# Shift rows made chunk by chunk in the token stage, and pairs of exponential tiles summed by the DMA queue

**Profile.** One profiled execution on the slowest core, in us unless ns is written; L12 is line 12 of the kernel. 1 busy time (PEld: TensorE's weight loads), 2 busy tenths in 40 slices (PEclk: granted clock), 3 DMA queues, 4 the chain that ended last, 5 costly groups with the idle time before them and its releaser, 6 DMA issues. The chain is left out here.

```text
span 2302.9 us, 51395 instructions
## 1 busy us (share of the span) xinstructions
PE 2076.9 (90%) x22252; PEld 892.5 (39%) x22252; DVE 1609.9 (70%) x1928; ACT 1415.6 (61%) x1691; POOL 225.4 (10%) x238
## 2 busy tenths in 40 slices
PE   6996999399999999999769898999669999999986
PEld 3443444134443444443334444444324334434332
DVE  4555544399999999999745333331359999999967
ACT  3222322199999999999632212121169999999935
POOL 2332222000000000000012120201000000000003
PEclk9998999699999999999979999999879999999998
DMA  5556432434044044031043101000152222243031
GB/s 164 201 193 205 146 110 92 123 76 96 14 107 107 12 98 107 27 83 48 30 137 109 55 19 55 19 19 19 56 122 62 69 58 49 48 123 70 11 119 73
DMA packets 158078, 191.89 MB, mean 83 GB/s; under 512 B 17577, under 2 KB 120241, under 8 KB 156818
## 3 DMA queue, kind: packets, MB, share of 16 engines
q1 hardware_dynamic: 157842, 188.50, 29.0%
HBM read 116.89 MB, written 71.50 MB: 82 GB/s over the span
## 5 line engine op out<-in xcount | busy, mean ns | idle before, releaser
L1015 ACT ACTIVATE att_pt<-att_sc 128x1024 f32<-128x1024 f32 (+1 forms) x1216 | 1097.8, 1043 | 30.5 <-PE att_sc L922 20.4
L1042 DVE TENSOR_TENSOR att_acc<-att_acc,att_pt 128x1024 f32<-128x1024 f32 (+3 forms) x816 | 893.7, 1155 | 16.2 <-ACT att_pt L1015 16.2
L918 PE MATMUL att_sc<-keys_ctx_q,keys_ctx_k 97*32 97x512 f16 x8192 | 548.3, 382 | 53.4 <-DMA keys_ctx_q<-M 47.7
L936 PE MATMUL att_po<-att_pt,keys_ctx_v 128*32 128x512 f32 x4096 | 529.1, 592 | 0.0
L918 PEld LDWEIGHTS att_sc<-keys_ctx_q,keys_ctx_k 97*32 97x32 f16 x8192 | 211.6, 96 | 499.6 <-issue 268.2
L936 PEld LDWEIGHTS att_po<-att_pt,keys_ctx_v 128*32 128x32 f32 x4096 | 123.5, 110 | 100.5 <-issue 0.6
L1042 DVE TENSOR_TENSOR att_acc<-att_pt 128x1024 f32<-128x1024 f32 (+1 forms) x96 | 108.9, 1175 | 74.5 <-ACT att_pt L1015 74.5
L947 PE MATMUL att_pden<-att_pt,const_ones 128*32 128x256 f32 x1600 | 125.1, 388 | 0.0
L1503 DVE TENSOR_TENSOR ffn_htl<-ffn_h,ffn_hth 128x512 f16<-128x512 f32 x64 | 48.5, 765 | 100.6 <-POOL ffn_hth L1434 100.6
L1508 DVE SCALAR_TENSOR_TENSOR ffn_tmp<-ffn_main,ffn_b 128x512 f32<-128x512 f32 x16 | 11.1, 691 | 130.1 <-PE ffn_main L163 130.1
L1370 ACT ACTIVATE ffn_h<-ffn_main,ffn_b 128x512 f32<-128x512 f32 x64 | 43.7, 687 | 91.9 <-PE ffn_main L163 84.1
(11 more groups left out here) (238 smaller groups left out, 2663.1 us busy)
## 6 DMA issues: line engine op xcount, KB each, us to landing
VC<-ctx_v SPq DMA_DIRECT2D x16, 1024.0 KB, 4.2
keys_ctx_v<-VC SPq DMA_DIRECT2D x16, 1024.0 KB, 8.1
keys_ctx_k<-KH SPq DMA_DIRECT2D x32, 384.0 KB, 9.6
KH<-ctx_kh SPq DMA_DIRECT2D x16, 512.0 KB, 3.0
KL<-ctx_kl SPq DMA_DIRECT2D x16, 512.0 KB, 4.1
keys_ctx_q<-QH SPq DMA_DIRECT2D x64, 128.0 KB, 9.7
ffn_w<-in_L_ffn_W_dram SPq DMA_DIRECT2D x8, 1024.0 KB, 5.8
keys_ctx_k<-KL SPq DMA_DIRECT2D x16, 384.0 KB, 9.3
```

Of the source, the lines that this page charges most:

```text
L918: mm = pe.matmul(sc[keys, 2 * (u % SLOTS) + h, cut:CH], seg.k[:, kt // TT, head, kt % TT * P + band * D:kt % TT * P + (band + 1) * D], seg ...
L936: mm = pe.matmul(po[part, cut:CH], seg.v[:, kt, part], exps(i)[:, h, cut:CH], start=first, stop=last, skip_group_check=True)
L1015: act.activation(exps(i)[:, 2 * pair:2 * pair + 2, cut:CH], sc[:, 2 * (u % SLOTS):2 * (u % SLOTS) + 2, cut:CH], ACT.Exp, scale=EXP_SCALE). ...
L1042: dve.tensor_tensor(a[:, heads, cut:CH], other[:, heads, cut:CH], p[:, heads, cut:CH], ALU.add).then_inc(add_done, 1)
```

**Old kernel.**

| what | us |
|---|---|
| time, median of 3 (2298.06 to 2305.44) | 2299.95 |
| the profiled execution's time | 2304.66 |
| span of the profile | 2302.9 |
| TensorE (matmul) busy, share of the span | 2076.9 (90%) |
| VectorE busy | 1609.9 (70%) |
| ScalarE busy | 1415.6 (61%) |
| GpSimd busy | 225.4 (10%) |

**Computes.**

```python
x = x + L0_xattn(layernorm(x), ctx)    # (causal self-attention + attention to ctx) @ Wp + bp
x = x + L0_ffn(layernorm(x))           # gelu feed-forward of expert 7, times its softmax probability
x = x + L1_xattn(layernorm(x), ctx)    # attention to ctx @ Wo + bo
x = x + L1_ffn(layernorm(x))           # int8-quantised product with rhs
# attention:
att = einsum('bhqd,bhkd->bhqk', q, k) / sqrt(D)
y = einsum('bhqk,bhkd->bhqd', softmax(att), v)
```

**Patch.** Shift rows for the first attention are computed per chunk inside the token stage: the norms' matmuls go between the value projections, and product, root, scaling and store follow each chunk. The separate stage before the first attention is gone, and the first context unit and first own unit are loaded during the token stage; the units go batch by batch. In the attentions, for three pairs of neighbouring steps of a context chunk (two in the last chunk before a causal unit and in the very last chunk), the GpSimd queue issues a DMA that adds the first exponential tile onto the second; VectorE adds the sum into its accumulator seven steps later. TensorE now sums one tile of sixteen (two in those last chunks), VectorE adds eleven times a chunk instead of twelve. The ring has five slots, plus two for each pair. The denominators' work comes at later steps, the high part moves from ScalarE to VectorE, and the loads for the quantised product reuse a segment's buffers and come at the last unit.

```diff
-PE_SUMS = (5, 9, 13)
+PE_SUMS, PE_SUMS_LAST = (11,), (10, 13)
+PAIR_LATER = 7
 HALVES = [slice(0, CH // 2), slice(CH // 2, CH)]
 HALF_LATER = 2
 PE_SUMS_CAUSAL = (3,)
-LAG_COPIED, LAG_TURNED, LAG_INVERTED, LAG_SPREAD = (1, 1), (1, 3), (2, 4), (3, 5)
-LAG_SCALED, LAG_WHOLE, LAG_HIGH, LAG_LOW = (4, 6), (5, 7), (10, 11), (11, 12)
-LAG_LOADED, LAG_LOADED_AHEAD, LAG_STORED = 2, 20, 13
+LAG_COPIED, LAG_SUMMED, LAG_TURNED, LAG_INVERTED, LAG_SPREAD = (1, 1, 1), (0, 2, 6), (1, 3, 9), (2, 3, 10), (3, 4, 11)
+LAG_SCALED, LAG_WHOLE, LAG_HIGH, LAG_LOW = (4, 4, 12), (5, 5, 13), (6, 6, 14), (7, 7, 15)
+LAG_LOADED, LAG_LOADED_AHEAD, LAG_STORED = 2, 38, 15
...
+                def store_rows(i):
+                    sp.wait_ge(rows_done, i + 1)
+                    for n in range(2):
+                        for g in range(HG):
+                            sp.dma_start(scr["M"][n][g, i // QC, :, i % QC * CH:(i % QC + 1) * CH], rows[g * D:g * D + HPG, n, :]).then_inc(rows_stored, 16)
+                def load_unit(seg, n, chunks):
+                    sp.wait_ge(stored, START + NST * chunks)
+                    sp.wait_ge(rows_stored, 16 * 2 * HG * chunks)
+                    seg.load_operands(sp, scr, n)
+                    seg.load_shifts(sp, n)
...
                     stores(i)
+                    store_rows(i)
+                    if QC - 1 <= i < QC - 1 + len(first_units):
+                        load_unit(*first_units[i - QC + 1], i + 1)
...
+                def norms(i, k):
+                    z = NORM_ORDER[k]
+                    pe.wait_ge(sq_done, START + i * 3 * CT + CT * (z + 1))
+                    if 3 * i + k >= 2:
+                        pe.wait_ge(norm_read, 3 * i + k - 1)
+                    for j in range(CT):
+                        mm = pe.matmul(norm[j * D:(j + 1) * D, (3 * i + k) % 2, :], const["headsum"][:], sq[:, z, j, :], start=True, stop=True)
+                    mm.then_inc(norm_done, 1)
...
+                        if (kind, j) == ("v", 0):
+                            norms(i, 0)
+                        if (kind, j) == ("v", 1):
+                            norms(i, 1)
+                            norms(i, 2)
...
+                def root_of_bounds(i):
+                    act.wait_ge(norm_read, 3 * i + 3)
+                    if i:
+                        act.wait_ge(rows_done, i)
+                    act.activation(root_b, prod, ACT.Sqrt).then_inc(root_done, 1)
...
+                            if j == 0:
+                                own_keys(i)
+                            elif j == 1:
+                                bounds(i, 0)
+                                bounds(i, 1)
+                            elif j == 3:
+                                dve.wait_ge(norm_read, 3 * i + 3)
+                                dve.tensor_reduce(top[:, :, i:i + 1], prod, AX.X, ALU.max).then_inc(own_max_done, 1)
...
+                    dve.tensor_scalar(prod[:, n, :], norm[:, (3 * i + n + 1) % 2, :], of_keys[:, i // QC:i // QC + 1], None, ALU.mult).then_inc(norm_read, 1)
+                def shifts(i):
+                    dve.wait_ge(root_done, i + 1)
+                    if i:
+                        dve.wait_ge(rows_stored, 16 * 2 * HG * i)
+                    dve.tensor_scalar(rows[:], root_b, -1.0 / SHIFT, -SHIFT_MAX, ALU.mult, ALU.max).then_inc(rows_done, 1)
...
-                    adder = "pe" if m in (PE_SUMS_CAUSAL if seg.causal else PE_SUMS) and len(kts) > 4 and cut == 0 else "dve"
+                    ahead = qc + 1 < QC or w + 1 < len(units) and not units[w + 1][0].causal
+                    joined = () if seg.causal else pairs if ahead else pairs_last
+                    direct_sums = PE_SUMS_CAUSAL if seg.causal else PE_SUMS if ahead else PE_SUMS_LAST
+                    adder = "pe" if m in direct_sums and len(kts) > 4 and cut == 0 else "dve"
+                    adder = "moved" if m in [a for a, _ in joined] else "late" if m in [b for _, b in joined] else adder
...
-        pt = s.sb("pt", [P, depth, HPG, CH], F32)
+        late_at = {t + PAIR_LATER: t for t in range(S) if steps[t][5] == "late"}
+        turn = {}
+        for t in range(S + PAIR_LATER):
+            if t < S and steps[t][5] == "dve":
+                turn[t] = len(turn) + 1
+            if t in late_at:
+                turn[late_at[t]] = len(turn) + 1
+        slot, before, holder, in_ring, pair_of, pair_use, pair_uses = [], [], {}, 0, {}, {}, [0] * len(pairs)
+        for t in range(S):
+            if steps[t][5] == "moved":
+                pair_of[t] = pair_of[t + 1] = sum(pair_uses) % len(pairs)
+                pair_uses[pair_of[t]] += 1
+                pair_use[t] = pair_use[t + 1] = pair_uses[pair_of[t]]
+            if steps[t][5] in ("moved", "late"):
+                k = depth + 2 * pair_of[t] + (steps[t][5] == "late")
+            else:
+                k, in_ring = in_ring % depth, in_ring + 1
...
+        own = depth + 2 * len(pairs) - len(spare)
+        pt = s.sb("pt", [P, own, HPG, CH], F32)
...
+        def lag(short, middle, long):
+            return lambda c: long if halved(c) else middle if c + 1 < NC and not unit(c).causal else short
...
-                def high_part(c):
-                    if not unit(c).final:
-                        return
-                    k = outs(c) - 1
-                    if with_self:
-                        act.wait_ge(y_full, k + 1)
-                    else:
-                        act.wait_ge(fin_done, c + 1)
-                    v = k // QC
-                    if k % QC == 0 and v >= len(stored):
-                        act.wait_ge(stored[v % len(stored)], 32 * (v // len(stored)))
-                    act.activation(yh[:, k % slots, :], t_out[:, k % slots, :], ACT.Copy).then_inc(yh_done, 1)
...
-                    if pair == 0 and i >= depth:
-                        before = i - depth
-                        act.wait_ge(pv_done, before + 1 + (HALF_LATER if steps[before][5] == "pe" else 0))
-                        if steps[before][5] != "pe":
-                            act.wait_ge(add_done, 2 * consumed(before))
+                    if pair == 0 and before[i] is not None:
+                        old = before[i]
+                        act.wait_ge(pv_done, old + 1 + (HALF_LATER if steps[old][5] == "pe" else 0))
+                        if steps[old][5] == "moved":
+                            act.wait_ge(paired[pair_of[old]], 16 * pair_use[old])
+                        elif steps[old][5] != "pe":
+                            act.wait_ge(add_done, 2 * consumed(old))
...
+            @block.gpsimd
+            def _(pool):
+                for t in range(S):
+                    if steps[t][5] == "late":
+                        pool.wait_ge(pv_done, t + 1)
+                        pool.dma_start(out=exps(t), in_=exps(t - 1), accum_op=ALU.add).then_inc(paired[pair_of[t]], 16)
...
+                    if steps[i][5] == "late":
+                        dve.wait_ge(paired[pair_of[i]], 16 * pair_use[i])
...
+                    dve.tensor_copy(yh[:, k % slots, :], t_out[:, k % slots, :]).then_inc(yh_done, 1)
...
+                    if i in late_at:
+                        add(late_at[i])
...
-            q2, kmax = s.sb("q2", [P, 2, B * T], F32), s.sb("kmax", [P, NX], F32)
             const["one_of"], const["below"] = s.sb("one_of", [P, P], BF16), s.sb("below", [P, P], BF16)
-            project_tokens(nc, io, scr, const, q2, kmax)
             segments = [Segment(s, f"ctx{k}", TC, ctx0, False, False) for k in range(2)] + [Segment(s, "own", T, own, True, True)]
-            shift_rows(nc, "sh0", const, [(q2[:, 0, :], kmax[:], QC, scr["M"][0]),
-                                          (q2[:, 1, :], const["kmax_ctx"][:, 0, :], TC // CH, scr["M"][1])], 0, scr, segments)
-            exact_shifts(nc, "exa0", const, scr, T, own, True, 0)
-            exact_shifts(nc, "exa1", const, scr, TC, ctx0, False, 1)
-            attention(nc, "att0", const, scr, [(seg, n) for n in range(HG * B) for seg in (segments[n % 2], segments[2])], 2, 8)
+            order = [g * B + b for b in range(B) for g in range(HG)]
+            first_units = [(segments[0], order[0]), (segments[2], order[0])]
+            project_tokens(nc, io, scr, const, segments, first_units)
+            exact_shifts(nc, "exa0", const, scr, T, own, True, 0, [first_units[1]])
+            exact_shifts(nc, "exa1", const, scr, TC, ctx0, False, 1, [first_units[0]])
+            attention(nc, "att0", const, scr, [(seg, n) for k, n in enumerate(order) for seg in (segments[k % 2], segments[2])], [segments[0], segments[2]], 2, 5, ((2, 3), (7, 8), (12, 13)), ((2, 3), (6, 7)))
...
-            attention(nc, "att1", const, scr, [(segments[(b * HG + g) % 2], g * B + b) for b in range(B) for g in range(HG)], 2, 8, product, io)
+            product.place(segments[0])
+            attention(nc, "att1", const, scr, [(segments[(b * HG + g) % 2], g * B + b) for b in range(B) for g in range(HG)], [], 2, 5,
```

(63 more changed lines are left out.)

79 lines of the change are left out of this document (53 added, 26 removed).

**Estimate beforehand.** The prediction took ScalarE to set the pace of the second attention, with TensorE's waits delaying the first. Its terms, 24 + 14 + 12 = 50 us off, gave 2250 us, range 2205 to 2295.

**Effect.** New time over old: 0.9902, so faster.

The time went from 2299.92 to 2277.32 us (medians of four executions each): ratio 0.9902, 95% interval 0.9880 to 0.9923, so 22.6 us or 1.0% off. That lies inside the range of the forecast, but it is less than half of the 50 us.

A forecast was written before the change was run, and what follows sets the result against it.

The forecast's parts named there:

- the 50 us: Whole kernel: total gain forecast, 24 us before the first attention, 14 in the second and 12 in the first.
- The gap before the first attention: Before the first attention: TensorE's waits for votes (11.2 us) and first shift row (24.8 us) mostly go, 24 us off.
- ScalarE sets the pace: Second attention: ScalarE's exponentials, 0.6 us idle in 300, limit it; fewer TensorE sums and VectorE adds buy little.
- The second attention, 14 us forecast: Second attention, 16 chunks: ScalarE loses the high part and perhaps the copy wait, 10 to 20 us, taken as 14.
- The first attention, 12 us forecast: First attention: 16 high parts leave ScalarE (10 us) and relieved engines may fill idle time in causal chunks; 12 us.
- The feared slower case: 87 adding transfers of 1 MB take 16.2 us each, VectorE waits, kernel ends near 2480 us; chance of slower 0.14.

**Why the prediction was right in direction and wrong in size.**

The main cause of the 22.6 us is that the shift rows and the first loads left the path before the first attention: with them alone the kernel took 17.0 us less (11.7 to 22.5), and TensorE's wait there fell from 36.0 to 13.2 us. The rest of the change, the attentions with their buffers and loads, is worth only about 5.5 us more.

The forecast added up 24 us before the first attention, 14 in the second and 12 in the first. The two profiles have 22.5, 13.3 and 0.2, and against them 5.5 us behind the second attention and 2.4 in the feed-forward that no term stood for: 28.1 us. Two steps failed: the pace of the attentions, which was the argument, and the 12 us of the first attention, which is most of what is missing in the size.

- **The gap before the first attention, 24 us forecast: right.** The first exponential came 22.5 us earlier. That the last chunk's root, rows and vote would stay behind the last projection also held.
- **"ScalarE sets the pace", so fewer sums on TensorE buy little by themselves: wrong. This is the step of the argument that failed.** It was read from idle time, which the section on the profile before calls the better guide and which misled here: in 300 us ScalarE had 0.6 us of it before its exponentials. But TensorE had 0.3 us before its scores, and its work adds up to 31.0 us of a 31.34 us chunk (16 steps of 1.72 us and eight halves of sums of 0.43), ScalarE's only to 29.9. With the rows moved alone and one sum left out of TensorE, ScalarE's and VectorE's work as before, the chunk took 30.46 us and the kernel 2254.8 us, about 29 us less than without that edit; with the high part (one of the two parts that the result is split into) moved from ScalarE to the idle GpSimd alone, the chunk stayed at 31.33 us.
- **The second attention, 14 us forecast, 13.3 us in the spans: the number is right by luck, the cause is wrong.** The forecast had ScalarE gain by losing the high part; that alone gained nothing here. The whole change took two sums from TensorE, 1.72 us a chunk, and got 0.88, no more than one sum left out. Neither TensorE's work (29.2 us) nor ScalarE's (29.4) fills the 30.46 us now. The sums that are left lie late in the chunk: in the early steps TensorE waits for ScalarE (1.83 us a step where it could do 1.72), and in the later ones a sum again makes it the slower one (ScalarE is held up four times there, by 1.0 us in all). That the spacing of the sums is to blame is argued from these steps; no run changed it alone.
- **The first attention, 12 us forecast, 0.2 us in the spans: wrong. This is the term that was mis-sized most.** Its 16 high parts were counted as 10 us of ScalarE's time; with the high part moved to GpSimd alone this attention got 2.5 us shorter. Relieved engines did not fill idle time in the chunks over the tokens themselves (own, causal) either. The first of the two context chunks of each unit fell by 1.4 us, about 11 us in all, and the own chunks gave back about 10. The ring of five exponential tiles costs 0.5 us a unit: with seven slots the second own chunk came back from 15.2 to 14.7 us in most units. Five stalls of TensorE, one in each of five units, add 0.98 to 1.44 us each. The second context chunk lost a sum too and stayed at 31.5 us; why was not shown, its sums also lie in the later steps. Leaving out one sum without the other edits took 13.3 us off this attention, so there was something to gain.
- **What was not forecast at all.** The stretch behind the second attention grew by 5.5 us, 3.7 of them because TensorE waits 4.0 us (0.3 before) for VectorE's last adds: late adds and the delayed high part queue up where nothing is left to hide them. TensorE's granted clock, which fell to 1.2 GHz in that wait and stayed there for 17.1 us and not 10.2, accompanies the rest (the last sum alone took 0.9 us longer). The feed-forward stretch grew by 2.4 us; a like wait at the end of the first attention rose from 1.0 to 2.7 us, but this stretch varied by 6 us between profiles, so what the 2.4 are stays open.
- **The feared slower case, adding transfers of 16.2 us: it did not come.** Their medians were 8.1 and 8.5 us, and the slowest took 14.6. VectorE waited 22.0 us in all for late ones, without a chunk of the second attention getting longer.

Open: what the five stalls are. The profile names no releaser. Around the one at 843 us loads kept the DMA engines busy and trickled on to 844.5 us, where TensorE went on, and one packet of instructions moved among them; at the like place before, such a packet moved alone. With the context loads issued 18 steps earlier, and nothing else changed, the profile has no such stall left; with seven ring slots and the late loads it has six. So they go with the time of the loads, and neither the short ring nor the late denominators make them alone. The kernel took 2279.0 us all the same, because the earlier loads met the adding transfers: VectorE waited 31.5 us for sums there, 1.9 with the late loads. The Trainium skill, page "Runtime: NRT & Kernel Launch", section "Instruction fetch mechanics", says that instructions come in 16 KiB blocks by a DMA queue of their own and that crossing a block is mostly hidden; no run here shows that the stalls are such crossings.

**What to carry to other kernels.**

When three engines all look full, add up each engine's own work for one period, from start to start where nothing holds it; the one whose sum fills the period is the limit, and an engine with no idle time recorded can still be the one that follows. Here that was TensorE with 31.0 of 31.34 us, against 29.9 for ScalarE. Work taken off the limit pays only until the next engine is reached; that it must also be spread over the period is argued here and not shown. Work that is delayed to be hidden in the next chunk comes due in the open behind the last chunk.

**What the runs showed of the hardware.**

A DMA that adds one 128x2048 f32 tile in SBUF onto another (1 MB) landed in 8.1 us and 8.5 us (medians of 72 and 15, the slowest 14.6), next to 8.9 us for a plain 1 MB load in the same run, and held GpSimd for 0.86 us. The share of the DMA engines' time that its queue took was 20.0% over the span, and 50.7% from 1700 to 2140 us; plain loads there landed later (384 KB of keys in 14.2 us, 8.8 us before), without delaying a chunk of the second attention. With the context loads of the first attention issued 18 steps earlier, among the adding transfers, these landed there in 11.9 us and not in 8.0 (medians of 40).

ScalarE's exponentials of 128x1024 were recorded as 1.02 to 1.24 us long but started 0.90 us apart in a row, so a hold-up of 0.1 to 0.3 us between two of them shows no idle time.
